# Two row scatters of a group separated in GpSimd's order

### What is the reference?

```python
x = x + self_attention(layernorm(x))                  # 16 heads, causal
x = x + cross(layernorm(x), ctx)                      # 16 heads, no softmax; a layer norm of its own inside
x = x + experts(layernorm(x))                         # 8 experts
# experts: assign = argmax(x @ centroids.T); xhat = norm(x)
#   y = x + relu((xhat*g[e]+b[e]) @ w1[e].T + b1[e]) @ w2[e].T + b2[e]
#   out = alpha*y + (1-alpha)*x, alpha = sigmoid(x . centroid), e = assign
```

### What was edited?

The scatter function issues one tile's scatter for each call, and `std_x1` of stage 5 stands between the two calls; before, both scatters came first.

```diff
-            def scatter_rows(g):
+            def scatter_rows(g, j):
 
                 wait(po, po_r, g.n, "mr")
                 wait(po, ac_r, g.n, "id")
                 wait(po, dv_r, g.n, "al")
                 wait(po, dv_r, g.n, "si")
-                for j in range(J):
-                    v.indirect_dma_start(
-                        out=rows, out_offset=bass.IndirectOffsetOnAxis(ap=sli[g.par][:, j:j + 1], axis=0),
-                        in_=pay[g.par][:, j, :], in_offset=None).then_inc(d_s[g.par], 16)
+                v.indirect_dma_start(
+                    out=rows, out_offset=bass.IndirectOffsetOnAxis(ap=sli[g.par][:, j:j + 1], axis=0),
+                    in_=pay[g.par][:, j, :], in_offset=None).then_inc(d_s[g.par], 16)
...
                 stage(g, 6, offset_x1)
-                stage(g, 8, scatter_rows)
+                stage(g, 8, scatter_rows, 0)
                 stage(g, 5, std_x1)
+                stage(g, 8, scatter_rows, 1)
                 stage(g, 2, rotated)
```

### Where does the old version spend its time?

One profiled execution on the slowest core, in us unless ns is written; L12 is line 12 of the kernel. 1 busy time (PEld: TensorE's weight loads), 2 busy tenths in 40 slices (PEclk: granted clock), 3 DMA queues, 4 the chain that ended last, 5 costly groups with the idle time before them and its releaser, 6 DMA issues. The chain is left out here.

```text
span 663.3 us, 25381 instructions
## 1 busy us (share of the span) xinstructions
PE 583.4 (88%) x7967; PEld 432.5 (65%) x7999; DVE 505.7 (76%) x1771; ACT 448.0 (68%) x1156; POOL 490.8 (74%) x928
## 2 busy tenths in 40 slices
PE   4568999999999999999999999977439999999993
PEld 2336666666666666666666666646329998898982
DVE  4967898888888988898888888755557666666662
ACT  3546886777777877787777777743327767777671
POOL 4114687877888788878877788756827989988895
PEclk9779999999999999999999999987759999999997
DMA  4933212111111111111111110000022222222210
GB/s 128 141 105 114 90 35 61 42 35 35 47 54 35 37 49 52 35 35 54 49 34 35 47 56 27 27 27 15 18 72 60 59 62 61 63 64 56 66 47 8
DMA packets 53600, 35.38 MB, mean 53 GB/s; under 512 B 14416, under 2 KB 49873, under 8 KB 53472
## 3 DMA queue, kind: packets, MB, share of 16 engines
q1 hardware_dynamic: 48000, 24.16, 14.0%
q0 software_dynamic: 4320, 8.66, 3.9%
q10 hardware_dynamic: 1152, 0.94, 0.5%
HBM read 24.46 MB, written 9.74 MB: 52 GB/s over the span
## 5 line engine op out<-in xcount | busy, mean ns | idle before, releaser
L1232 DVE TENSOR_REDUCE mx<-quad 128x16 f32<-128x1024 f32 x64 | 75.4, 1220 | 34.3 <-PE quad L626 34.3
L1603 POOL DMA_INDIRECT expert_rows<-pay,sli x64 | 65.5, 1024 | 40.5 <-DVE pay L1336 27.9
L1645 POOL DMA_INDIRECT out<-yo,idi x71 | 76.7, 1080 | 19.2 <-issue 11.6
L928 ACT ACTIVATE ex<-qk,cf 128x512 f32<-128x512 f32 x128 | 81.8, 713 | 0.0
L851 PE MATMUL quad<-w,hT 128*128 x568 | 76.6, 278 | 1.1 <-DVE yb L1451 1.1
L944 ACT ACTIVATE prob<-quad 128x1024 f32<-128x1024 f32 x64 | 62.0, 1021 | 15.5 <-PE quad L661 15.5
L851 PEld LDWEIGHTS quad<-w,hT 128*128 128x128 f32 x568 | 69.7, 193 | 2.4 <-issue 2.2
L1433 DVE TENSOR_SCALAR xh<-rb 128x128 f32<-128x128 f32 x71 | 46.5, 655 | 30.9 <-issue 25.8
L1636 POOL TENSOR_SCALAR bs<-rb 128x128 f32<-128x128 f32 x71 | 56.8, 799 | 10.6 <-DMA rb<-expert_rows 6.7
L626 PE MATMUL quad<-ex,qk 32*64 32x256 f32 x1024 | 54.1, 399 | 1.2 <-issue 0.3
L982 ACT COPY av<-side 128x256 f32<-128x256 f32 x32 | 11.9, 372 | 51.2 <-remote 37.2
(11 more groups left out here) (195 smaller groups left out, 1650.0 us busy)
## 6 DMA issues: line engine op xcount, KB each, us to landing
rb<-expert_rows SPq DMA_DIRECT2D x71, 68.0 KB
xin<-in_x SPq DMA_DIRECT2D x32, 128.0 KB, 2.4
cin<-in_ctx SPq DMA_DIRECT2D x32, 128.0 KB, 2.8
xr<-in_x SPq DMA_DIRECT2D x32, 128.0 KB, 2.5
w<-in_w1t SPq DMA_DIRECT2D x4, 512.0 KB, 4.7
w<-in_w2t SPq DMA_DIRECT2D x4, 512.0 KB, 4.9
out<-yo,idi POOLq DMA_INDIRECT x71
expert_rows<-pay,sli POOLq DMA_INDIRECT x64
```

What stands on the lines that cost most here:

```text
L928: act(ex[g.par][:, i, :, :].rearrange("p a t -> p (a t)"), qk[g.par][:, :, :].rearrange("p a t -> p (a t)"), ACT.Copy, scale=own4[:, i:i + ...
L1232: v.tensor_reduce(mx[g.par][:, 2 * h_:2 * h_ + 2, :], quad[:, 2 * h_:2 * h_ + 2, :].rearrange("p r (h k) -> p r h k", k=SQ), AX.X, ALU.max ...
L1603: v.indirect_dma_start(out=rows, out_offset=bass.IndirectOffsetOnAxis(ap=sli[g.par][:, j:j + 1], axis=0), in_=pay[g.par][:, j, :], in_offs ...
L1645: v.indirect_dma_start(out=o_rows, out_offset=bass.IndirectOffsetOnAxis(ap=idi[b.c % 4][:, 0:1], axis=0), in_=yo[b.c % 4][:, :], in_offset ...
```

### What were the times without the change?

| what | value |
|---|---|
| time, median of 3 runs | 665.38 us (664.91 to 667.58) |
| profiled execution, its own time | 665.08 us |
| its span | 663.3 us |
| TensorE (PE) busy | 583.4 us, 88% |
| VectorE (DVE) busy | 505.7 us, 76% |
| ScalarE (ACT) busy | 448.0 us, 68% |
| GpSimd (POOL) busy | 490.8 us, 74% |
| row scatters of stage 8 (GpSimd) | 64, 1024 ns each, 40.5 us idle before them |

### What happened to the run time?

Change in run time: +2.2%.

The changed kernel takes 681.34 us (median of 10 runs, 678.36 to 683.62), the kernel before 665.65 us (10 runs): 1.022 times as long, 95% interval 1.0188 to 1.0252. The profiled execution took 679.02 us, its span is 677.1 us, against 663.3 us.

A forecast was written before the change was run, and what follows sets the result against it. TensorE, busy 317.86 of 330.00 us, was taken to bound the steady rounds; some 0.9 us per round on GpSimd would be absorbed, a critical-path sum of about 0, giving 665.5 us, range 661 to 671.

The forecast's parts named there:

- TensorE sets the pace, and GpSimd matters only where its result comes last: Steady rounds: TensorE busy 317.86 of 330.00 us, GpSimd 266.38; GpSimd counts only where another engine gets its result last.
- An earlier `mr` buys nothing: End of the deviation: ScalarE's xn reads mr directly behind other work, without idle time, so finishing mr sooner gains nothing.
- `qk` starts some 0.9 us later: GpSimd after the second scatter: waiting for mv_T, deviation, then scatter delay the product qk some 0.9 us past 315.57 us.
- 1.27 us of slack at `mt`, of which 0.35 us stay: Sum mt ends 1.27 us before TensorE reads it; the 0.9 us delay fits, with about 0.35 us left.
- The next round's first scatter, which had waited 0.98 us, takes most of the delay back: Start of GpSimd's next round: the first scatter's 0.98 us wait for VectorE absorbs most of the 0.9 us delay.
- the way to the slower side: Passing mt to TensorE costs over 0.35 us; TensorE loses about 0.2 us in 32 rounds, about 672 us; slower: 0.24.

### Why was the prediction wrong?

Main cause: the change put the second scatter into a ring, a loop of engines that wait for each other: VectorE's `mv_T`, GpSimd's deviation, `qk` and `mt`, TensorE's line 640 (the reader of `mt`), and back to VectorE. GpSimd's part of that ring, from `mv_T` to `mt`, grew from 5.05 to 6.65 us, only 6.1 to 6.2 us fitted, and the excess was added to every round: 13.32 us became 13.79 us, which over 32 rounds would be 15.0 us of the 15.7 us measured (665.65 to 681.34 us). Moved out of that stretch, behind `mt`, with the deviation still between the two scatters, the second scatter left no loss (659.40 us); with both scatters in the stretch the kernel took 724.06 us. Left in its place but without its repeated waits it made the stretch 6.21 us, which just fits, and the kernel took 666.60 us.

- *TensorE sets the pace, and GpSimd matters only where its result comes last.* The second half held: `mt` became that result. The first half was a poor reading of a 96% busy share: with the second scatter moved behind `mt` and `zn` the rounds took 13.17 us, so TensorE's work was not the floor.
- *An earlier `mr` buys nothing.* No run contradicts it. From the end of `mv_T` to the end of `mr` it took 2.02 us in the round read before and takes 1.80 us in the one read after.
- *`qk` starts some 0.9 us later.* This term was mis-sized, and it decides the sign. From the end of `mv_T` to the start of `qk` it was 1.98 us and is 3.55 us (means of the rounds): 1.57 us later. The prediction took the idle time ahead of the second scatter as 0.30 us (0.61 us, +0.31), the scatter as 0.96 us (1.08 us, +0.12), left out the 0.20 us from VectorE's end to GpSimd's start, and 0.04 us ahead of `qk`; 0.9 + 0.31 + 0.12 + 0.20 + 0.04 = 1.57 us. Most of the 0.61 us comes from the four waits, which each call of the scatter function now repeats: without them the gap is 0.17 us and the kernel takes 666.60 us. They are no price in themselves: with the two calls side by side the same waits cost nothing (665.39 us).
- *1.27 us of slack at `mt`, of which 0.35 us stay.* The slack was rightly read (1.18 us in the mean, 0.10 us of it needed for the handover), and the prediction named TensorE running short of `mt` as the way to the slower side, though for a dear handover: that took 0.10 us, and what failed was the size of the delay. With 1.57 us the slack is exceeded by about 0.5 us; the prediction had 0.35 us of it left.
- *The next round's first scatter, which had waited 0.98 us, takes most of the delay back.* It did not. That wait shrank to 0.28 us, but the delay had already reached TensorE through `mt` and VectorE through `shift`, and came back to GpSimd as a later `mv_T`: GpSimd waits for it 1.2 to 1.4 us in every round.

### What carries over to other kernels?

Whether idle time of an engine can be shifted at no cost depends on the ring of engines that passes through it: add up the stretch from the result it waits for to the first result that another engine is short of, and compare it with the slack there. Work for which nobody waits (here a scatter) belongs behind the last urgent result, not between two urgent ones. A function that is split in two repeats its waits; check in the trace what stands ahead of the second call.

### What did the runs show of the hardware that was not expected?

- The same four waits ahead of a scatter cost 0.44 us behind a 0.2 us operation (idle time 0.61 us with them, 0.17 us without) and nothing behind another scatter of about 1 us (0.30 us with and without). The traces hold 25445 instructions with the second set of waits and 25381 without, 64 more, which is two for each of the 32 groups. The Trainium skill says on the page "Perfetto Trace Analysis", section "Identifying Dependency Chains", that an instruction which waits on several engines may get separate semaphore instructions ahead of it for the further conditions; the two extra instructions agree with that (the four waits are for GpSimd, ScalarE and, twice, VectorE). The same page of the Trainium skill, section "DMA Instruction — SWDGE (GPSIMD)", has the sequencer go on to the next instruction once one lies in the wait queue; that would let the waits pass while a scatter runs, which fits the two gaps, but no run shows the queue itself.
- The scatter's own record is longer behind another operation than behind a scatter: 1.07 to 1.21 us against 0.95 to 0.96 us, over all kernels here between 100 and 435 us.
- TensorE's busy time is not a fixed amount of work. The 800 matmuls of line 626 in 25 rounds count 44.9 us before and 28.8 us with the second scatter moved behind `mt` and `zn`:

```profile
L626 PE MATMUL quad<-ex,qk 32*64 32x256 f32 x800 | 44.9, 391 | 1.0
```

```profile
L626 PE MATMUL quad<-ex,qk 32*64 32x256 f32 x800 | 28.8, 388 | 0.0
```

  The first line is of the kernel before, the second of that variant (busy us, mean ns of one | idle time before); the mean of one matmul is nearly the same, so the first sum holds time between their starts, and the weight loads of that line sat idle for 22.4 us before and 10.6 us in that variant, by what the profile calls "issue". In the kernel before, ScalarE's `av` also waits some 1.6 us in a round for something that the profile calls only "remote", and in the changed kernel, in the same 330 us, not at all. What stretches line 626 before, and so what held the kernel before at 13.32 us, stays open.
